# Four-byte step tables, and the softmax of capsule passes 2 and 3 handled in pairs of steps with the scaling on GpSimd

## The edit

- `key_row` and `chunk_tab` hold 4-byte integers in place of 2-byte ones; a value of theirs that a semaphore is waited for with is masked with 255 first.
- In capsule passes 2 and 3 VectorE sums the exponentials of two steps with one instruction and inverts the sums of two steps with one instruction, at every odd step. It no longer scales: GpSimd does that, ahead of each message.
- `prob`, `psums` and, in these passes, the messages have four buffers (two of the messages lie in `wide`).
- TensorE's sums in these passes run four steps behind, not three, so VectorE's addition to `acc` runs five behind; a window of table entries is now rounded up to whole rounds of four, which for VectorE there is 8 entries back instead of 4.
- VectorE's reduction to logits comes last in the step; ScalarE's copy of the one-hots comes ahead of the exponential and belongs to this step instead of the one before, and the load of a later step's one-hots follows it.

```diff
--- before.py
+++ after.py
@@ -50,7 +50,7 @@
 
 def build(nc, x_in, src_in, dst_in, dst_rows_in, row_last_in, last_row_in, last_col_in, attr_in, w1, b1, w2, b2, w_mean, b_mean,
           w_edge, b_edge, w_out, b_out, gamma, beta, out):
-    fp32, bf16, i32, u16 = mybir.dt.float32, mybir.dt.bfloat16, mybir.dt.int32, mybir.dt.uint16
+    fp32, bf16, i32 = mybir.dt.float32, mybir.dt.bfloat16, mybir.dt.int32
     ALU = mybir.AluOpType
     ACT = mybir.ActivationFunctionType
     AX = mybir.AxisListType.X
@@ -103,10 +103,11 @@
         zu = sb("zu", [P, 2, TILES * P])
         wide_o = zu[:, :, :].rearrange("p i (t f) -> p i t f", f=P)
         logit = sb("logit", [P, 2, TILES * CAPS])
-        prob = sb("prob", [P, 2, TILES * CAPS])
+        prob = sb("prob", [P, HOTS, TILES * CAPS])
         prob_n = sb("prob_n", [P, 2, TILES * CAPS])
-        psums = sb("psums", [P, 2, TILES])
+        psums = sb("psums", [P, HOTS, TILES])
         msg = sb("msg", [P, 2, TILES * P])
+        msgs = [msg[:, 0, :], msg[:, 1, :], *(wide[:, i, :, :].rearrange("p t f -> p (t f)") for i in range(2))]
         attr_c = sb("attr_c", [P, 2, TILES * D_EDGE])
         attr_t = sb("attr_t", [TILES * D_EDGE, 2, P])
 
@@ -115,14 +116,14 @@
         last_col = sb("last_col", [P, 2], i32)
         iota = sb("iota", [P, 256])
         iota_c = sb("iota_c", [P, 2])
-        key_row = sb("key_row", [1, CHUNKS], u16)
+        key_row = sb("key_row", [1, CHUNKS], i32)
         key_col = sb("key_col", [P, 2])
         tmp_row = sb("tmp_row", [1, CHUNKS], i32)
         tmp_col = sb("tmp_col", [P, 2], i32)
         low_row = sb("low_row", [1, CHUNKS])
         low_col = sb("low_col", [P, 2])
         before = sb("before", [P, 2, 256])
-        chunk_tab = sb("chunk_tab", [1, 256], u16)
+        chunk_tab = sb("chunk_tab", [1, 256], i32)
         minus_block = sb("minus_block", [P, 256])
         minus_row0 = sb("minus_row0", [P, 256])
         node_id = sb("node_id", [P, NB])
@@ -203,6 +204,10 @@
         hot16_ready = sem("hot16_ready")
         hots_saved = [sem(f"hots_saved{k}") for k in range(HOTS)]
         hots_loaded = [sem(f"hots_loaded{k}") for k in range(HOTS)]
+        exp_summed = sem("exp_summed")
+        exp_inverted = sem("exp_inverted")
+        pair_summed = sem("pair_summed")
+        pair_inverted = sem("pair_inverted")
         share_ready = sem("share_ready")
         share_seen = sem("share_seen")
         turned = sem("turned")
@@ -255,6 +260,10 @@
                 chunk_tab[0:1, ds(s0, n)], engines=[engine], min_val=0, max_val=CHUNKS - 1,
                 skip_runtime_bounds_check_because=BY_TABLE)[1]
 
+        def in_range(value):
+
+            return value & 255
+
         def block_of(s, chunk):
             return ((s + 0) - chunk).with_bounds(min_val=0, max_val=BLOCKS - 1)
 
@@ -310,25 +319,27 @@
 
 
 
-            def rounds(s0, first, n):
-                chunks = chunks_of(engine, s0 if first else s0 - UNROLL, n if first else UNROLL + n)
-                off = 0 if first else UNROLL
+            window = UNROLL * max(1, math.ceil(lag / UNROLL))
+
+            def rounds(s0, n, back):
+                chunks = chunks_of(engine, s0 - back if back else s0, back + n)
                 for k, s in enumerate(steps_from(eng, s0, n)):
-                    body(s, k, lambda d, k=k: chunks[off + k - d], lambda d, k=k: not first or k >= d)
-            assert (STEPS - UNROLL) % unroll == 0
-            rounds(0, True, UNROLL)
-            with eng.Fori(0, (STEPS - UNROLL) // unroll) as g:
-                rounds(g * unroll + UNROLL, False, unroll)
+                    body(s, k, lambda d, k=k: chunks[back + k - d], lambda d, s=s: not s.fixed or s + 0 >= d)
+            heads = next(n for n in range(window // UNROLL, STEPS) if (STEPS - n * UNROLL) % unroll == 0)
+            for head in range(heads):
+                rounds(head * UNROLL, UNROLL, min(head * UNROLL, window))
+            with eng.Fori(0, (STEPS - heads * UNROLL) // unroll) as g:
+                rounds(g * unroll + heads * UNROLL, unroll, window)
             if lag:
-                chunks = chunks_of(engine, STEPS - UNROLL, UNROLL)
+                chunks = chunks_of(engine, STEPS - window, window)
                 for k, s in enumerate(steps_from(eng, STEPS, lag)):
-                    body(s, k, lambda d, k=k: chunks[UNROLL + k - d], lambda d, k=k: d > k)
+                    body(s, k, lambda d, k=k: chunks[window + k - d], lambda d, k=k: d > k)
 
         assert GROUPS % 2 == 1 and UNROLL % HOTS == 0
 
         def message(eng, buf, chunk, shares):
             return eng.tensor_tensor(
-                msg[:, buf, :].rearrange("p (c d) -> p c d", d=CAP_DIM),
+                msgs[buf].rearrange("p (c d) -> p c d", d=CAP_DIM),
                 ring_flat[:, ds(ring_at(chunk), TILES * P)].rearrange("p (c d) -> p c d", d=CAP_DIM),
                 prob_n[:, shares, :].unsqueeze(2).to_broadcast([P, TILES * CAPS, CAP_DIM]), ALU.mult)
 
@@ -338,7 +349,7 @@
             return s.in_rounds(16, 16 * (1 + (n - 1) * (STEPS // HOTS)))
 
 
-        SUM_LAG = {CAPS1: 2, CAPS2: 3, CAPS3: 3}
+        SUM_LAG = {CAPS1: 2, CAPS2: 4, CAPS3: 4}
 
         def piece(buf, q):
             return buf[:, q * PIECE:(q + 1) * PIECE]
@@ -431,7 +442,7 @@
                     if p == CAPS1:
                         sp.wait_ge(z_saved[j], (q + 1) * 16)
                         sp.sem_inc(z_seen, 1)
-                    sp.wait_ge(step_summed, key + (1 + STEPS * p))
+                    sp.wait_ge(step_summed, in_range(key) + (1 + STEPS * p))
                     sp.sem_inc(slot_free, 1)
 
                 def keys_of(c0, n):
@@ -534,10 +545,15 @@
                 G = STEPS * (CAPS1 + m)
 
                 def body(s, k, chunk, have):
-                    pool.wait_ge(step_summed, s + (G - 1))
+                    pool.wait_ge(pair_inverted, s + (2 - k % 2 + STEPS * (m - 1)))
+                    nc.gpsimd.tensor_tensor(prob_n[:, k % 2, :].rearrange("p (t c) -> p t c", c=CAPS),
+                                            prob[:, k % HOTS, :].rearrange("p (t c) -> p t c", c=CAPS),
+                                            psums[:, k % HOTS, :].unsqueeze(2).to_broadcast([P, TILES, CAPS]),
+                                            ALU.mult).then_inc(share_ready, 1)
                     pool.wait_ge(share_ready, s + (G + 1))
                     pool.sem_inc(share_seen, 1)
-                    message(nc.gpsimd, k % 2, chunk(0), k % 2).then_inc(msg_ready, 1)
+                    pool.wait_ge(step_summed, s + (G + 1 - HOTS))
+                    message(nc.gpsimd, k % HOTS, chunk(0), k % 2).then_inc(msg_ready, 1)
                 over_steps(pool, ENGINE.Pool, body, 0, LONG)
 
             for n, p in enumerate(GATHERS):
@@ -644,7 +660,7 @@
 
             def plain_pass(p):
                 def body(s, k, chunk, have):
-                    pe.wait_ge(landed, chunk(0) + (1 + CHUNKS * p))
+                    pe.wait_ge(landed, in_range(chunk(0)) + (1 + CHUNKS * p))
                     rows = ring_of(p)[:, ds(ring_at(chunk(0), p), TILES * P)]
                     sum_step(s, k, p, lambda t: rows[:, t * P:(t + 1) * P], plain_sums)
                 over_steps(pe, ENGINE.PE, body, 0)
@@ -652,6 +668,7 @@
             def caps_pass(n, p):
                 G = STEPS * p
                 lag = SUM_LAG[p]
+                slots = 2 if p == CAPS1 else HOTS
 
                 def body(s, k, chunk, have):
                     if have(0):
@@ -679,7 +696,7 @@
                     if have(lag):
                         pe.wait_ge(msg_ready, s + (G + 1 - lag))
                         sum_step(s.back(lag), k - lag, p,
-                                 lambda t: msg[:, (k - lag) % 2, t * P:(t + 1) * P])
+                                 lambda t: msgs[(k - lag) % slots][:, t * P:(t + 1) * P])
                 over_steps(pe, ENGINE.PE, body, lag, UNROLL if p == CAPS1 else LONG)
 
             def edge_pass():
@@ -842,21 +859,25 @@
                         act.wait_ge(turned, s + (G + 1))
                         nc.scalar.activation(hots[:, k % HOTS, 1, :], ps_t[k % 2][:, :], ACT.Copy)\
                           .then_inc(hot_t_ready, 1)
+                    if have(0) and p != CAPS1:
+                        act.wait_ge(hots_loaded[k % HOTS], hots_there(s, n))
+                        act.wait_ge(step_summed, s + (G + 1 - HOTS))
+                        nc.scalar.activation(onehot[:, k % HOTS, :, :].rearrange("p t f -> p (t f)"),
+                                             hots[:, k % HOTS, 0, :], ACT.Copy).then_inc(hot_ready, 1)
+                        if not (s.fixed and s + HOTS >= STEPS):
+
+
+                            act.wait_ge(u_ready, s + (G + 1))
+                            act.wait_ge(hot_ready, s + (G + 1))
+                            load(s.back(-HOTS), k)
                     if have(1):
 
                         act.wait_ge(logit_ready, s + G)
```

(68 more changed lines are left out.)

## The program it belongs to

```python
xc = _l2norm(x.reshape(num_node, NUM_CAPS, dpc))   # 8 capsules of 16
z = xc[src]
u = xc
for _ in range(NITER):                             # 3
    p = jnp.einsum('ecd,ecd->ec', z, u[trg])
    p = jax.nn.softmax(p / TAU, axis=1)
    msg = z * p[:, :, None]
    u = jax.ops.segment_sum(msg, trg, num_segments=num_node)
    u = _l2norm(u + xc)
```

## Where the time went without the edit

| what | value |
| --- | --- |
| time, median of 3 runs | 6935.66 us (6934.65 to 6937.2) |
| the profiled execution | 6944.01 us, span 6941.8 us |
| TensorE matmul (PE) busy | 4210.4 us, 61% of the span |
| VectorE (DVE) busy | 3250.2 us, 47% |
| ScalarE (ACT) busy | 1100.9 us, 16% |
| GpSimd (POOL) busy | 4460.2 us, 64% |
| mean granted TensorE clock | 0.676 of full |
| message on GpSimd, in the capsule passes 2 and 3 | 488 times, mean 1059 ns |
| capsule passes 2 and 3 in the span | about 3330 to 4560 us |

### One profiled run, no edit

The page is one execution under the profiler, slowest core; times in us unless marked ns, Lnnn a source line. Parts: engine busy times, 40 slices in busy tenths (PEclk is TensorE's granted clock), DMA queues, the critical chain, the costliest instruction groups (busy, mean ns, idle before and its releaser), DMA issues.

```text
span 6941.8 us, 104791 instructions
## 1 busy us (share of the span) xinstructions
PE 4210.4 (61%) x24944; PEld 3394.0 (49%) x24945; DVE 3250.2 (47%) x8290; ACT 1100.9 (16%) x2520; POOL 4460.2 (64%) x4563
## 2 busy tenths in 40 slices
PE   1444444444443666665677677744444458999997
PEld 1443444344443555555677577733444444444444
DVE  5222223222225777777777777762222244333335
ACT  0000000000002333333333333220000011111112
POOL 6777775777773777776344344437777747776662
PEclk9985555555556888787899899865555565555555
DMA  3111112111111455444566466631111111111110
GB/s 115 52 52 51 51 52 59 52 52 51 51 52 52 161 164 164 160 158 153 167 192 193 147 188 193 186 87 51 52 51 52 51 46 50 51 49 45 44 45 32
DMA packets 354862, 637.48 MB, mean 92 GB/s; under 512 B 85485, under 2 KB 120442, under 8 KB 354170
## 3 DMA queue, kind: packets, MB, share of 16 engines
q0 software_dynamic: 127936, 263.97, 14.0%
q10 hardware_dynamic: 105408, 191.94, 8.9%
q1 hardware_dynamic: 121466, 181.04, 7.8%
HBM read 500.81 MB, written 135.79 MB: 92 GB/s over the span
## 4 chain that ended last, share of the span: by engine, by line
POOL 40%; PE 21%; issue 19%; DVE 8%; DMA 4%; DVEq 3%; POOLq 3%; ACT 2%; ACTq 0%; SPq 0%
POOL u_parts L560 31%; PE ps_sum L641 10%; POOL ring L560 8%; PE ps_u L696 7%; PE ps_u L674 3%; DMA hots<-hot_rows 2%; POOLq L254 2%; DVE zu L1227 2%; DVEq L254 1%; DMA u_parts<-table,rows_idx 1%; POOL msg L330 1%; ACT attr_t L889 1%; DVE acc L1049 1%; PE ps_a L691 1%; DVE logit L1236 1%
## 5 line engine op out<-in xcount | busy, mean ns | idle before, releaser
L560 POOL DMA_INDIRECT u_parts<-table,rows_idx x3136 | 3057.0, 975 | 1217.2 <-issue 914.0
L641 PE MATMUL ps_sum<-msg,onehot 128*128 128x128 f32 x7808 | 1471.9, 348 | 99.1 <-POOL msg L330 78.0
L641 PEld LDWEIGHTS ps_sum<-msg,onehot 128*128 128x128 f32 x7808 | 1280.7, 249 | 489.9 <-issue 366.6
L641 PE MATMUL ps_sum<-u_parts,onehot 128*128 x2928 | 720.6, 431 | 883.8 <-SPq L427 796.5
L641 PE MATMUL ps_u<-u_parts,onehot 128*128 x2928 | 704.1, 421 | 801.0 <-SPq L427 715.8
L1035 DVE SCALAR_TENSOR_TENSOR onehot<-dst,minus_row,iota 128x512 f32<-128x512 f32 x1220 | 913.2, 749 | 554.0 <-issue 333.4
L641 PEld LDWEIGHTS ps_sum<-u_parts,onehot 128*128 128x128 f32 x2928 | 636.3, 323 | 966.4 <-issue 966.1
L641 PEld LDWEIGHTS ps_u<-u_parts,onehot 128*128 128x128 f32 x2928 | 620.2, 315 | 883.1 <-issue 883.1
L674 PE MATMUL ps_u<-u_parts,hots 128*128 x8784 | 744.2, 236 | 474.2 <-ACT hots L843 220.8
L330 POOL TENSOR_TENSOR msg<-ring,prob_n 128x512 f32<-128x512 f32 x488 | 515.6, 1059 | 786.3 <-DVE prob_n L1211 707.0
L560 POOL DMA_INDIRECT ring<-table,rows_idx x784 | 796.9, 1017 | 315.4 <-issue 227.1
(11 more groups left out here) (152 smaller groups left out, 2444.4 us busy)
## 6 DMA issues: line engine op xcount, KB each, us to landing
hots<-hot_rows ACTq DMA_DIRECT2D x488, 256.0 KB, 3.1
ring<-z_rows SPq DMA_DIRECT2D x392, 256.0 KB, 3.3
hot_rows<-hots ACTq DMA_DIRECT2D x244, 256.0 KB
u_parts<-table,rows_idx POOLq DMA_INDIRECT x3136, 2.5
z_rows<-ring SPq DMA_DIRECT2D x196, 256.0 KB, 2.4
ring<-table,rows_idx POOLq DMA_INDIRECT x784
table<-acc SPq DMA_DIRECT2D x9, 1024.0 KB, 5.1
x<-in_x SPq DMA_DIRECT2D x1, 3328.0 KB, 11.6
```

The costliest lines, as they stand in the source:

```text
L560: nc.gpsimd.indirect_dma_start(out=slot(p, j)[:, t * P:(t + 1) * P], out_offset=None, in_=tables[p], in_offset=bass.IndirectOffsetOnAxis(a ...
L641: last = nc.tensor.matmul(sums[k % len(sums)][:, 0:P], lhsT=onehot[:, k % HOTS, t, :], rhs=rows(t), start=(t == 0), stop=(t == TILES - 1))
```

## Forecast, written ahead of the run

With VectorE relieved, TensorE's 1.62 us was to govern the step: 1.8 us a round from that plus 1.5 us from waits, less 0.9 us of load, net 2.4 us, about 96 us over 40 rounds; 6840 us forecast, range 6680 to 6940.

## Timing with the edit

Change in run time: +1.7%.

The changed kernel takes 7055.37 us (7044.99 to 7066.07) against 6935.42 us, a ratio of 1.0173 (95% interval 1.0162 to 1.0184): 120 us slower, where 6840 us had been forecast.

A forecast was written before the change was run, and what follows sets the result against it.

The forecast's parts named there:

- earlier one-hot loads: Capsule passes 2 and 3: with four message buffers, about 1.5 us a round less waiting for messages and transfers.
- An entry costs the same at four bytes: Chunk table loads: about 0.22 us an entry on VectorE, assumed unchanged when entries go from two bytes to four.
- the fast side: Both capsule passes and the edge pass: four-byte entries loading in half the time gain some 150 us more.
- Net 2.4 us a round: Capsule passes 2 and 3: gains less VectorE's longer load, over 40 rounds about 96 us saved.
- 0.9 forecast: VectorE's table load in passes 2 and 3: 20 entries, five steps behind, take 0.9 us more.
- TensorE's 1.62 us: Undisturbed step, passes 2 and 3: VectorE falls from 1.77 to about 1.52 us, so TensorE governs, saving 1.8 us a round.
- 1.5 forecast: GpSimd in passes 2 and 3: scaling plus its 1.06 us message take an estimated 1.5 us a step, below TensorE.
- strongest opposite, 7030 us: Passes 2 and 3: paired messages hold TensorE back 0.8 us a pair, 4.8 us a round; chance of slower 0.15.
- The edge pass stays: Edge pass: its time was to stay unchanged, taking an entry to cost the same at four bytes.

## Looking back

### Why the prediction was wrong

**The main cause is a ring of waits that the forecast never looked for.** In capsule passes 2 and 3 ScalarE was put in the order one-hot copy, issue of a load, exponential. The copy of step k waits for the destination sum of step k-4, since its buffer comes free then. Behind it stands the exponential of step k-1. With sums of exponentials taken by pairs, the second exponential of a pair so stands behind the destination sum of the first step of the pair before, and that sum behind the message, the scaling and the inverse of that pair. Once round is 5.28 us in the trace of the changed kernel, 5.97 us where part of TensorE's work runs at the lower level, and it yields two steps: 2.71 us a step on the mean, where the kernel before had 2.44. With the exponential alone put ahead of the copy the kernel took 6680 us instead of 7055; with the pairs alone undone, 6706 us; with the issue of the load alone put behind the exponential, 6835 us. So pairs and order together cost 350 to 375 us, and neither does without the other.

The step of the forecast that failed is its term for the move of the copy: together with four buffers of messages, "earlier one-hot loads" were to take about 1.5 us from the waits of each round of 12 steps. The forecast looked at the load that comes earlier and not at the exponential that now stands behind the copy's wait. In its place this order, with the pairs, cost 375 us over 40 rounds, 9.4 us a round.

**"An entry costs the same at four bytes" was wrong.** On VectorE 8 entries took 1.83 us and 16 took 3.61 before, 8 took 0.595 and 20 took 1.35 after, which is 0.22 and 0.063 us for each further entry. The tables alone took the kernel from 6934 to 6748 us. The Trainium skill, in Runtime: NRT & Kernel Launch, under Instruction fetch mechanics, states about 200 ns a register for a `TENSOR_LOAD`, with a view to the register loads that the runtime injects. For the table in SBUF here the two-byte entries agree with it at 0.22 us, the four-byte ones at 0.063 us do not, and the measurement decides. The forecast did name entries at half the price, worth 150 us, as the fast side. The gain was 162 us with the ring standing, 186 us in the kernel before and 281 us with the ring open. With the tables alone the granted clock was 1.00 instead of 0.91 in the stretch from 3340 to 3740 us, which the forecast had not counted; how much of the gain that is, no run tells.

**"Net 2.4 us a round" from the rest, 96 us, was wrong in its size and, at the old price of an entry, in its sign.** With the exponential ahead of the copy, which opens the ring, and two-byte tables the kernel took 6961 us against 6941 for the kernel before. VectorE did get what was forecast: its load of 20 entries took 4.47 us, 0.87 us more than 16 (0.9 forecast), and it was busy 1.61 us a step instead of 1.84. But an undisturbed step did not fall to TensorE's 1.62 us, it stayed at 1.78. GpSimd needed 1.56 to 1.63 us for scaling and message (1.5 forecast) and still waited 0.24 to 0.33 us once a pair for the inverse, so it was not the limit. The trace shows a second ring there: on VectorE a pair's inverse stands behind the addition of the destination sum of the first step of the pair before, and that sum behind the message and the scaling that the inverse before released. Once round is 3.55 us for two steps, and 3.47 us with four-byte tables. That this second ring sets the undisturbed step is read from the timelines and was not tested by a run.

Besides, VectorE's longer load is up to 35 us (0.87 us in 40 rounds, an estimate that hides none of it), and GpSimd's own table load, 3.6 us, shows more than before: of 300 us GpSimd stood 29.6 us with nothing to wait for but its own queue, where the kernel before shows 6.5 us. With four-byte tables the same rest gains: 6680 us with the ring open against 6748 us with the tables alone, 68 us.

**The forecast's strongest opposite, 7030 us, is near the 7055 measured by luck.** It had messages in pairs behind the inverse, with a dependent scaling and a table load on a GpSimd without slack, hold TensorE back 0.8 us for every pair. Without ScalarE's order in the way this side cost some 20 us at the old price of an entry and nothing at the new one. The 120 us come from ScalarE's order, less what the tables and the rest gained.

**"The edge pass stays" held.** Its table loads got shorter too, but TensorE was busy 733 of 800 us there at a granted clock of 0.50, before and after (6000 to 6800 us). The time ahead of the first message of pass 2 changed from 3327.0 to 3320.6 us and the time behind the last of pass 3 from 2369.8 to 2367.2 us; between them it went from 1245.0 to 1363.6 us. The change acted in passes 2 and 3.

The sum, by measured steps from the kernel before: four-byte tables -186 us, the pairs, the scaling on GpSimd, the buffers, the lag and VectorE's order -68 us, ScalarE's order together with the pairs +375 us; this comes to 7055 us from 6934. With the tables last the same parts are +20, +257 and -162 us. The parts of the middle term were not timed one by one.

### What to carry to other kernels

When an instruction is moved on an in-order queue, list the waits that now stand ahead of everything behind it, follow each back through the engines, and see whether the path returns. The length of such a ring over the number of steps that it yields is a floor under the step, whatever the engines' busy shares. Doing two steps with one instruction can lower that number: here a ring that spanned three steps came to span the two of one pair. Once a ring is open, look for the next longest. And a gain in one part (here the tables) can hide behind a loss in another, so parts of one change are best timed by themselves.

### What the runs showed of the hardware

- On VectorE loading registers from a table in SBUF cost 0.063 us for each further entry of four bytes (8 entries 0.595 us, 20 entries 1.354 us) and 0.22 us for each of two bytes (8 entries 1.83 us, 16 entries 3.61, 20 entries 4.47). On TensorE 16 entries took 1.10 against 3.80 us.
- The granted clock in the stretch from 3340 to 3740 us was 0.91 in the kernel before, with pauses of TensorE of 3.8 us for table loads, and 1.00 with pauses of 1.1 us. In the changed kernel, with the ring, it was 0.90, and 1.00 once the ring was 0.86 us shorter.
- On ScalarE the issue of a load between the copy and the exponential kept them 0.66 us apart, though the issue itself took 0.34 us; with the issue behind both, the exponential started 0.53 us after the copy's start instead of 1.29 us.
- On GpSimd a tensor operation of 128x32 took 0.24 us and the message that depends on it began 0.31 to 0.39 us after its end; on VectorE the same scaling held 0.10 us of issue, as other work ran between it and what depended on it.
